# Two unread 512-column products at the head of each row-making step

## The diff under test

Ahead of a step's wait and of its load of offsets, TensorE gets two products of 512 columns each. They read 125 partitions of `hs`, the bf16 pieces of h, and write PSUM bank 7, which nobody reads in this phase and which nothing else writes then.

```diff
+IDLE_PRODUCTS, B_IDLE = 2, 7
 B_AGG, B_EXTRA, B_GROUP, B_HT = 0, 2, 3, (2, 7)
...
                 def quad(t, s, i):
+
+                    for _ in range(IDLE_PRODUCTS):
+                        T.matmul(ps[:, B_IDLE, :], hs[0:NP, 0:P], hs[0:NP, 0:BANK], start=True, stop=True)
                     pe.wait_ge(oh_made, t + (n * NQ + 1))
                     need(pe, z_out, t + (n * NQ - 1))
```

## The computation

```python
h = jnp.maximum(_layernorm(x, axis=-1), 0.0)
x = x + _L0_gnn_ref(h, edge_index, edge_weight)          # segment_sum(h[src] * w, dst)
h = jnp.maximum(_layernorm(x, axis=-1), 0.0)
x = x + _L1_gnn_ref(h, edge_attr_48, src, dst, L1_gnn_eps)  # segment_sum(relu(h[src] + attr), dst)
h = jnp.maximum(_layernorm(x, axis=-1), 0.0)
x = x + _L2_gnn_ref(h, L2_gnn_w, L2_gnn_b, src, dst, edge_weight)
h = jnp.maximum(_layernorm(x, axis=-1), 0.0)
x = x + _L3_gnn_ref(h, edge_weight1, L3_gnn_weight1, L3_gnn_weight2, L3_gnn_bias1, L3_gnn_bias2, src, dst, edge_type_8)
```

## The kernel as it stood

| what | value |
|---|---|
| time, median of 3 (lowest to highest) | 13067.79 us (13056.42 to 13076.42) |
| the profiled execution: time, span | 13056.86 us, 13054.6 us |
| TensorE products (PE) busy | 7133.8 us, 55% |
| GpSimd (POOL) busy | 8649.4 us, 66% |
| VectorE (DVE) busy | 6858.9 us, 53% |
| ScalarE (ACT) busy | 1165.3 us, 9% |
| products of line 1338, all three layers | 39168, 1829.2 us busy |
| granted TensorE clock, mean over the span | 0.686 |

### Its profile

The page is one execution under the profiler, slowest core; times in us unless marked ns, Lnnn a source line. Parts: engine busy times, 40 slices in busy tenths (PEclk is TensorE's granted clock), DMA queues, the critical chain, the costliest instruction groups (busy, mean ns, idle before and its releaser), DMA issues.

```text
span 13054.6 us, 236385 instructions
## 1 busy us (share of the span) xinstructions
PE 7133.8 (55%) x82225; PEld 6808.1 (52%) x82226; DVE 6858.9 (53%) x7299; ACT 1165.3 (9%) x2448; POOL 8649.4 (66%) x8470
## 2 busy tenths in 40 slices
PE   3444454470057799777997888995222222222223
PEld 3444444470057788677887778885222222222223
DVE  8999999931034588644887448872111111111111
ACT  0000000000022100122222220001000000000000
POOL 5777777777788766787663005534777777777776
PEclk8666666655556799655997559997555665555555
DMA  4222221220068644588775774342111111111111
GB/s 106 88 83 86 66 64 59 64 64 8 1 197 262 203 115 115 166 259 249 231 231 179 233 233 122 114 107 61 19 20 20 20 20 20 19 20 20 20 19 25
DMA packets 1027599, 1306.68 MB, mean 100 GB/s; under 512 B 244302, under 2 KB 829392, under 8 KB 1025007
## 3 DMA queue, kind: packets, MB, share of 16 engines
q1 hardware_dynamic: 261352, 530.65, 13.6%
q0 software_dynamic: 317440, 452.07, 13.2%
q10 hardware_dynamic: 448704, 322.58, 8.3%
HBM read 877.54 MB, written 524.56 MB: 107 GB/s over the span
## 4 chain that ended last, share of the span: by engine, by line
POOL 44%; issue 22%; PE 20%; DVE 10%; DVEq 3%; SPq 1%; ACT 0%; DMA 0%; POOLq 0%; ACTq 0%
POOL ov L716 23%; POOL sorted_attr L646 17%; PE ps L1338 14%; DVE ov L1158 6%; PE ps L1370 4%; POOL zlo L669 4%; DVE ov L1154 2%; DVE ov L1152 1%; DVEq L1125 1%; PE ps L1447 1%; PE ps L1434 1%; DVEq L1124 1%; ACT ov L778 0%; SPq L445 0%; DVE accbuf L1141 0%
## 5 line engine op out<-in xcount | busy, mean ns | idle before, releaser
L716 POOL DMA_INDIRECT ov<-table,idx x3224 | 3080.0, 955 | 1216.8 <-issue 982.2
L1383 PE MATMUL ps<-ov 128*48 128x112 f32 x6448 | 1168.9, 375 | 2906.5 <-DVE ov L1188 2906.5
L699 POOL DMA_INDIRECT ov<-z,idxb x1488 | 1521.2, 1022 | 1826.1 <-issue 1185.1
L646 POOL DMA_INDIRECT sorted_attr<-h x2236 | 2196.2, 982 | 725.6 <-issue 681.4
L1383 PEld LDWEIGHTS ps<-ov 128*48 128x48 f32 x6448 | 1104.7, 191 | 2970.4 <-issue 2970.4
L1338 PE MATMUL ps<-big,ov 125*128 x39168 | 1829.2, 212 | 1362.2 <-DVE ov L1095 800.1
L1370 PE MATMUL ps<-ov 128*48 128x112 f32 x23808 | 2360.0, 260 | 227.5 <-DVE ov L1158 227.2
L1338 PEld LDWEIGHTS ps<-big,ov 125*128 125x128 bf16 x39168 | 1701.5, 118 | 1489.9 <-issue 1461.9
L1370 PEld LDWEIGHTS ps<-ov 128*48 128x48 f32 x23808 | 2277.3, 123 | 309.9 <-DVE ov L1158 194.0
L1095 DVE TENSOR_SCALAR ov<-ov,pidx 125x2048 bf16<-125x2048 uint8 x816 | 1081.2, 1325 | 1881.3 <-PE ps L1338 1205.5
L1286 PE MATMUL ps<-ov,big 128*128 128x96 f32 x6448 | 1062.1, 346 | 1275.5 <-DVE ov L960 658.2
(11 more groups left out here) (164 smaller groups left out, 4476.7 us busy)
## 6 DMA issues: line engine op xcount, KB each, us to landing
z<-ov ACTq DMA_DIRECT2D x816, 384.0 KB
ov<-zlo SPq DMA_DIRECT2D x816, 256.0 KB
sorted_attr<-nought SPq DMA_DIRECT2D x124, 768.0 KB
ov<-sorted_attr SPq DMA_DIRECT2D x496, 192.0 KB, 3.1
h<-in_edge_attr_dram SPq DMA_DIRECT2D x86, 624.0 KB
ov<-table,idx POOLq DMA_INDIRECT x3224, 2.4
sorted_attr<-h POOLq DMA_INDIRECT x2236
ov<-z,idxb POOLq DMA_INDIRECT x1488
```

What stands on the lines that cost most here:

```text
L646: E_.indirect_dma_start(sorted_attr, bass.IndirectOffsetOnAxis(where[:, q, c:c + 1], 0), of[:, q, c, :], None).then_inc(attr_put[q], 16)
L699: E_.indirect_dma_start(rows[:, q, u].rearrange("p e f -> p (e f)"), None, z, bass.IndirectOffsetOnAxis(idxb[:, q, u:u + 1], 0)).then_inc( ...
L716: E_.indirect_dma_start(gath[:, b, q, c, :], None, table3, bass.IndirectOffsetOnAxis(idx3[:, b, q * H + c:q * H + c + 1], 0)).then_inc(gat ...
L1383: last = T.matmul(ps[0:D, B_AGG + b, 0:W], gath[:, b, q, c, :], hot3[:, q, c, :], start=(q == 0 and c == 0), stop=(q == 1 and c == H - 1))
```

## On the chip

Run time stayed within half a per cent, down by 0.29%.

The changed kernel takes 13030.69 us (median of 7 runs, 13013.56 to 13044.75) against 13067.79 us for the kernel before (7 runs). The ratio is 0.9971, 95% interval 0.9961 to 0.9981: 0.29% faster, some 37 us over 816 row-making steps. The profiled execution of the changed kernel took 13044.75 us, the slowest of its seven; that is only 12 us less than the profiled one of before.

A forecast was written before the change was run, and what follows sets the result against it. The prediction took TensorE to pace row-making, mostly at the lower clock. Steps falling from 2.86 to 2.77 us, 0.08 us less by its count, over 816 steps gave 65 us less: 13000 us, range 12890 to 13240.

The forecast's parts named there:

- the 48 products of a step gain 0.3 us by the clock: TensorE in row-making: a step's 48 products take 2.27 us at 1.2 GHz and 1.98 us at 2.4 GHz.
- the higher clock would hold in 85% of the steps: TensorE, nearly always busy after the change, runs about 85% of row-making steps at 2.4 GHz, the rest at 3.15 us.
- The opposing way: Row-making: short products let the clock fall back for half the steps or more; 13130 to about 13300 us; slower 0.40.
- The step at the higher clock: Row-making step bound by issue: 1.98 us products, some 0.65 load, under 0.1 issuing the two products; 2.70 us.
- the two products are free because they fill the gap: Head of step: 1,024 columns, 0.85 us at 1.2 GHz or 0.43 at 2.4, run during the offsets' load without lengthening it.
- What GpSimd allows: GpSimd scatters in two layers: 468 scatters, 18 jobs of 16 steps' worth, 786 us, allow 2.73 us per step.
- The sum: Row-making: 0.85 x 2.70 + 0.15 x 3.15 = 2.77 us a step, 0.08 us less than 2.86, over 816 steps.
- forecast of 65 us less: Whole kernel: 0.08 us less per step over 816 row-making steps, giving 13000 us; chance of faster 0.48.

The follow-up runs named there:

- run 192: Not a run's label: 192 products of 48 columns in an unbroken run on TensorE took 6.59 us, 34 ns each.

## Afterwards

### Why the forecast of a small gain was right, and where its steps were off

The cause of the 0.29% is the clock. With the two 512-column products at the head of each step TensorE's granted clock in row-making rose from between 0.55 and 0.60 up to 1.00. With the same two products cut to 32 columns it stayed at 0.60 and the time was that of the kernel before, ratio 1.0006 (0.9997 to 1.0015) where the full products gave 0.9971 (0.9961 to 0.9981). The Trainium skill says in "TensorE: Matmul & The Clock Gate", section "Part 1: The HAM clock gate", that the engine is throttled by default and that activity releases it; the rise with the full products agrees.

- **That the 48 products of a step gain 0.3 us by the clock** was right: 1.98 us against 2.27.
- **That the higher clock would hold in 85% of the steps** was low: it held in practically all, 1.00 in the steady part of each layer. In the forecast's own terms, with 2.70 us a step at the higher clock and 3.15 at the lower, that is worth another 55 us (0.15 x 0.45 x 816). The opposing way, that the clock falls back because short products leave the array partly empty, did not come about.
- **The step at the higher clock** was forecast as 1.98 us plus 0.65 for the load of the offsets plus up to 0.1 for issuing, 2.70 us. It was 2.83, 2.81 and 2.75 us in the three layers. In the third, which has no scatters beside it, the time from the end of the 48 to the next 48 is 0.77 us on average (2.75 - 1.98), so the term for load and issue was somewhat small. Loading the offsets once per layer took the load and its 12 register additions out of the steps and brought a step of the third layer of the kernel before from 2.81 to 1.82 us, so it is these that hold the step and not the array. The additions are no part of the idle time: in the trace they run from 7503.1 to 7504.5 us, while the 48 products that begin at 7503.17 us are issued. That explains why 0.3 us of faster products give 0.06 us of step: the idle time after the 48 grew from 0.53 us (2.81 - 2.28) to 0.77. That the sequencer's run ahead of a slow array is what had hidden part of the load is a reading; no run shows it alone. The Trainium skill, "Runtime: NRT & Kernel Launch", section "Instruction fetch mechanics", gives about 200 ns for each register that a TENSOR_LOAD brings in, and by its figure four would take an estimated 0.8 us. The 0.77 us here is of that size, but no run times the load of the offsets by itself.
- **That the two products are free because they fill the gap** was true in part only. Moved behind the load, where they do not fill it, they made a step of the third layer 0.03 us longer (2.78 us), and not 0.43: the 48 that follow a busy array take 1.75 us in place of 1.98, and the idle time behind them is 0.60 us in place of 0.77. What makes them nearly free is that the array does not set the step, wherever they stand in it. But 0.03 us is half of what a step had gained, so the place mattered as well. Where the gap was gone altogether they cost 0.20 us a step, 2.02 against 1.82.
- **What GpSimd allows** is the step that failed. It was put at 2.73 us a step, from 18 jobs of 16 steps each in 786 us. But there are 17 times 16 steps in a layer, and the 18 jobs must all be done: 786 / 272 = 2.89 us a step, so GpSimd had no slack in the first layer, where its last scatter began at 4445.8 us and the last product at 4448.6. In the changed kernel TensorE's stretches shortened by 9.9, 21.3 and 16.0 us, 47 us together. In the first two layers GpSimd's own scatters now came last, and the time from the first of the 48-column products to the first gather changed by +4.8, -16.4 and -16.1 us only: 28 us saved in that one execution, so 20 us were lost to GpSimd. Part of this is open: its last scatter in the first layer began 12.7 us later than before (4458.5 us), and with the two products moved behind the load it began at 4444.9 us. With 912 of the 988 scatters beside row-making left out of both kernels (38 jobs with 2 scatters each in place of 26), on another chip, GpSimd no longer came last and the products gained 49.8 us. That agrees, but does not prove it, as the interval of the 37 us reaches to 51. The changed kernel's steps then took 2.75, 2.75 and 2.74 us, so the scatters had also made its steps in the first two layers longer; by which path is not shown.
- **The sum** has a slip: 2.86 us a step before, less the 2.77 us forecast, is 0.09 and not 0.08, and over 816 steps 73 us and not 65. That it took the first layer's 2.86 us for all three mattered little, since the steps were 2.86, 2.89 and 2.81 us, 2.85 on average. TensorE's own stretches show 47 / 816 = 0.058 us.

That the forecast of 65 us less came near the measured 37 us is in part luck. With the higher clock in all steps, as it was, its own terms give 2.86 - 2.70 = 0.16 us a step, 131 us. The steps of 2.83, 2.81 and 2.75 us in place of 2.70 took about 80 us of that back (0.096 x 816), and the wait for GpSimd some 20 more.

### What to carry to other kernels

A raised clock is worth what the array's own time is worth in the step: before adding work to raise it, look whether the array or the issue between two bursts sets the step. Here the four register loads and their additions were worth 2.2% of the time, nearly all of it in the layer with no scatters, and the clock 0.29%. Where they were gone the clock rose by itself, to 0.99 in that layer and to 0.80 in the other two, and the added work cost 0.6%. When an engine that was second on the path had finished within a few microseconds of the first, count its whole load over the stretch; a rate per job hides the job that is extra.

### What the runs showed of the hardware

- Two added products of 32 columns a step left the granted clock at 0.60 to 0.61, two of 512 gave 1.00.
- The same 48 products of 48 columns, each with its own 128-column weights, take 2.28 us at the lower clock, 1.98 us at the higher one right after a load of offsets, and 1.75 us when work has queued up; in an unbroken run 192 took 6.59 us, 34 ns each. The Trainium skill gives in "TensorE: Matmul & The Clock Gate", section "Wait — 56ns, not 53.3ns?", a floor of about 25 ns from start to start for small products; these stayed above it.
- Two back-to-back products of 512 columns show as 0.59 us at the higher clock with a mean of 0.38 us for one, so the second starts 0.21 us after the first.
- With the load gone, the third layer's step of 1.82 us was near two other limits: TensorE was busy for 280.4 of 300 us, and the DMA share of the stretch was 1.06 (363 GB/s), against 0.80 (233 GB/s) before. Which of them sets the step is not shown.
